# Value products of two attentions in three 16-bit parts instead of one 32-bit product

## Chip, cores and metric

The kernel runs on all 8 cores of one Trainium2 chip, each core with four of the 32 batches and all the weights, and the cores exchange nothing. The metric is the device time in microseconds of the slowest core; the median of the runs counts.

## The reference, cut to what matters

```
def _mha(q_in, k_in, v_in, wq, bq, wk, bk, wv, bv, wo, bo, mask):   # 16 heads of 16
    q, k, v = heads(q_in @ wq + bq), heads(k_in @ wk + bk), heads(v_in @ wv + bv)
    scores = einsum('bhqd,bhkd->bhqk', q, k) / 4
    scores = where(mask == 0, -1e9, scores)
    w = softmax(scores, axis=-1)
    return einsum('bhqk,bhkd->bhqd', w, v) -> (B, S, 256) @ wo + bo

a = _mha(x, x, x, s_..., tgt_mask);            x1 = _ln(x + a, ln1_g, ln1_b)     # "A"
a = _mha(x1, encoder_output, encoder_output, c_..., src_mask)
x2 = _ln(x1 + a, ln2_g, ln2_b)                                                    # "B"
f = relu(x2 @ ff_w1 + ff_b1) @ ff_w2 + ff_b2;  x3 = _ln(x2 + f, ln3_g, ln3_b)     # "C"
x = x + tanh(g_xattn) * x3
# "E": gated ffn on the layer-normed x, activations quantised to 8 bits,
# weights to -1, 0, 1:  x = x + tanh(g_ffn) * ffn(x)
```

x is (32, 128, 256) in fp32, the context has the same shape, DFF and INNER are 1024.

## The kernel before

A core works on its four batches in two groups (g = 0, 1) of two (b = 0, 1). A step is named `g:stage.what.b.part`. `Ap` and `Bp` are the projections of the first (causal, self) and second (cross) attention: `norm` is the layer norm ahead, `T` the transpose of its output, `Q`, `K`, `V` the linear layers, `inQ` and `inK` the DMAs that copy the 16-bit high and low halves of Q and K into the stacked tiles `stk`. In an attention (`A`, `B`), `smax` gives the row maxima (four steps of four heads; VectorE reduces), `M` transposes them, `scores` (two steps of eight heads) puts the transposed scores less the maximum into the one `st` tile of 1024 columns, ScalarE takes the exponential into a ring of NE = 4 slots of `e32`, and `values` multiplies the exponentials with v. v has a seventeenth column of ones for each head, so that `av` holds the sums of the softmax too. `O` transposes the divided output, `W` projects it, and `W` on VectorE and GpSimd (statistics, power, shift), `N` on ScalarE and GpSimd (scale and shift, gain and bias) make the layer norm. `C` is the feed-forward, `E` the quantised one (`GU` gate and up, `Q2` quantise, `DN` down). `set` steps prepare weights, masks and constants; `set.abs`, `mean`, `scale`, `clip` make the ternary weights.

The order of the steps on each engine is written out by hand in `ORDER`, one list for each engine, and each engine runs its list strictly in that order, waiting on semaphores. `BANK` says which of three PSUM banks (`lin_A`, `lin_B`, `lin_C`) a linear step uses; a bank is refilled when its reader before is done. Q and K already leave PSUM as 16-bit high and low parts: ScalarE writes the high part (L955), VectorE the rest (L1120). V leaves PSUM as one fp32 tile `v_all` by one VectorE copy (L560).

GpSimd (POOL) does the constants, the power of the variance (L1327), the shift (L1330), gain and bias (L1345, L1352) and nothing else in the attentions. At its start VectorE zeroes the unused upper rows of the four stacked tiles (L1044), before it waits for the constants and for x.

## Time and profile before

| | us |
|---|---|
| median of 3 runs | 217.4 (216.93 to 218.61) |
| profiled execution, own time | 218.75 |
| its span on the slowest core (core 6) | 216.8 |
| spans of the other seven cores | 212.8 to 215.2 |
| TensorE busy, core 6 | 170.9 |
| VectorE, ScalarE, GpSimd busy | 109.1, 75.1, 36.8 |

The span runs from the first to the last instruction of a core; the own time of the execution is what the runs measure. A TensorE instruction's recorded duration holds its latency, and the next one starts before it ends, so its pace is read from starts. An fp32 matmul is recorded as two load and matmul pairs.

### The profile page before, as it was taken

How to read it: one execution, taken by the hardware profiler on the slowest of the kernel's cores; microseconds unless marked ns; L12 is line 12 of the kernel's file. 1: busy time of each engine (PE TensorE's matmuls, PEld its weight loads, DVE VectorE, ACT ScalarE, POOL GpSimd, SP SyncE). 2: the span in 40 equal slices, each digit the busy share in tenths (PEclk: the TensorE clock that was granted, in tenths of full speed). 3: DMA queues.
4: the chain of work that ended last, by engine and by line, in shares of the span. 5: the costliest groups of instructions: out<-in, count | busy, mean ns of one | idle time of the engine just before them, and what ended most of it. 6: DMA issues, size and time to landing. Idle time of an engine off the chain costs nothing.

```text
span 216.8 us, 3075 instructions; the slowest of 8 cores (212.8 to 216.8 us)
## 1 busy us (share of the span) xinstructions
PE 170.9 (79%) x1152; PEld 136.0 (63%) x1154; DVE 109.1 (50%) x266; ACT 75.1 (35%) x109; POOL 36.8 (17%) x75
## 2 busy tenths in 40 slices
PE   0059899899999997669899999999577598246583
PEld 0048686699889794359788899878454266231162
DVE  6832448745462333844454684231363775633850
ACT  2142422362292820262250254211325232453442
POOL 7294000000053030400000153105320002010000
PEclk9999999999699985997557599999999999855858
DMA  6725979799800099128100000000000000000001
GB/s 120 246 91 155 140 114 120 188 242 268 144 4 2 3 162 205 20 51 190 51 3 0 2 3 2 0 0 3 0 0 0 0 3 0 24 0 24 0 0 48
DMA packets 8022, 14.25 MB, mean 66 GB/s; under 512 B 1456, under 2 KB 6214, under 8 KB 7369
## 3 DMA queue, kind: packets, MB, share of 16 engines
q1 hardware_dynamic: 7398, 13.92, 29.7%
q10 hardware_dynamic: 611, 0.15, 0.4%
q8 instruction: 9, 0.15, 0.3%
q14 instruction: 4, 0.03, 0.1%
HBM read 9.34 MB, written 0.54 MB: 46 GB/s over the span
## 4 chain that ended last, share of the span: by engine, by line
PE 65%; DVE 16%; ACT 9%; issue 5%; POOL 4%; POOLq 0%; DVEq 0%; ACTq 0%
PE av L817 15%; PE lin_C L670 10%; PE lin_A L670 7%; PE lin_B L670 6%; PE st L802 4%; PE st L804 4%; PE smax L774 3%; POOL lrs L1327 2%; DVE lst L1100 2%; ACT late L940 2%; PE st L797 2%; DVE stk_Q L1044 2%; DVE late L1230 2%; PE smax L767 1%; PE smax L770 1%
## 5 line engine op out<-in xcount | busy, mean ns | idle before, releaser
L817 PE MATMUL av<-v_all,e 128*128 128x17 f32 x256 | 34.6, 280 | 0.0
L817 PEld LDWEIGHTS av<-v_all,e 128*128 128x128 f32 x256 | 34.4, 216 | 0.3
L1327 POOL TENSOR_TENSOR lrs<-lve,neghalf 128x1 f32<-128x1 f32 (+1 forms) x14 | 8.7, 619 | 139.7 <-DVE lve L1110 139.7
L802 PE MATMUL st<-stk_Q,stk_K 128*128 128x128 f16 x128 | 19.3, 236 | 2.7 <-ACT e L970 2.7
L802 PEld LDWEIGHTS st<-stk_Q,stk_K 128*128 128x128 f16 x128 | 13.9, 109 | 3.6 <-ACT e L970 3.3
L1134 DVE TENSOR_REDUCE nm_B<-smax 128x4 f32<-128x512 f32 x16 | 10.7, 687 | 8.7 <-PE smax L774 8.5
L774 PEld LDWEIGHTS smax<-stk_K,stk_Q 128*128 128x128 f16 x128 | 11.5, 110 | 5.8 <-issue 2.8
L774 PE MATMUL smax<-stk_K,stk_Q 128*128 128x128 f16 x128 | 14.4, 243 | 0.0
L710 PE MATMUL lin_A<-ident,h 128*128 128x128 f32 x16 | 3.0, 315 | 14.1 <-ACT h L940 13.4
L970 ACT ACTIVATE e<-st,xcol 128x1024 f32<-128x1024 f32 x8 | 8.9, 1113 | 13.7 <-PE st L804 13.7
L1134 DVE TENSOR_REDUCE nm_A<-smax 128x4 f32<-128x512 f32 x16 | 10.6, 686 | 5.4 <-PE smax L774 5.1
L710 PEld LDWEIGHTS lin_A<-ident,h 128*128 128x128 f32 x16 | 2.1, 165 | 14.3 <-issue 14.2
L970 ACT ACTIVATE e<-st 128x1024 f32<-128x1024 f32 x8 | 8.2, 1020 | 7.6 <-PE st L804 7.6
L804 PE MATMUL st<-mT_B,head_row 128*128 128x128 bf16 x64 | 10.4, 254 | 0.0
L1153 DVE RECIPROCAL rsum<-av 128x16 f32<-128x16 f32 x8 | 2.1, 256 | 15.4 <-PE av L817 15.4
L804 PE MATMUL st<-mT_A,head_row 128*128 128x128 bf16 x64 | 8.9, 219 | 0.0
L770 PE MATMUL smax<-xrow,huge_row 128*128 128x512 bf16 x16 | 7.8, 488 | 1.1 <-DVE nm_B L1134 1.1
L670 PE MATMUL lin_A<-hT_C,w 128*128 128x256 f32 x32 | 8.0, 380 | 0.0
L670 PE MATMUL lin_C<-hT_C,w 128*128 128x256 f32 x32 | 8.0, 380 | 0.0
L804 PEld LDWEIGHTS st<-mT_B,head_row 128*128 128x128 bf16 x64 | 7.4, 116 | 0.2
L804 PEld LDWEIGHTS st<-mT_A,head_row 128*128 128x128 bf16 x64 | 6.3, 98 | 1.9
L767 PE MATMUL smax<-mask_add,ident_huge 128*128 128x512 bf16 x16 | 6.5, 409 | 1.0 <-DVE nm_A L1134 1.0
(235 smaller groups left out, 363.9 us busy)
## 6 DMA issues: line engine op xcount, KB each, us to landing
w<-in_ff_w SPq DMA_DIRECT2D x2, 1024.0 KB, 8.0
late<-in_pairs SPq DMA_DIRECT2D x2, 512.0 KB, 6.3
stk_Q<-qk_AQ SPq DMA_DIRECT2D x8, 128.0 KB, 4.1
stk_K<-qk_AK SPq DMA_DIRECT2D x8, 128.0 KB, 4.7
late<-in_w_gate SPq DMA_DIRECT2D x1, 1024.0 KB, 5.9
late<-in_w_up SPq DMA_DIRECT2D x1, 1024.0 KB, 8.6
late<-in_w_down SPq DMA_DIRECT2D x1, 1024.0 KB, 12.7
stk_K<-qk_BK SPq DMA_DIRECT2D x8, 128.0 KB, 7.3
```

Of the source, the lines that this page charges most:

```text
L670: mm = eng.matmul(dst, lhs(k), rhs(k), start=(start and k == 0), stop=(end and k == n_k - 1))
L710: mm = eng.transpose(bank[:, at:at + P], src[:, b, c * P:(c + 1) * P], ident[:, :])
L767: eng.matmul(bank[:, :], ident_huge[:, :], mb.unsqueeze(1).to_broadcast([P, 4, P]), start=True, stop=True)
L770: eng.matmul(bank[:, :], huge_row[:, :], xrow[:, G * g + b:G * g + b + 1, :].to_broadcast([P, 4, P]), start=True, stop=True)
L774: mm = eng.matmul(bank[:, i * P:(i + 1) * P], stk[g, "Q"][:, h, tok], stk[g, "K"][:, h, tok], start=False, stop=True, skip_group_check=True)
L797: eng.matmul(st[:, k2 * 512:(k2 + 1) * 512], ident_huge[:, :], mbT.unsqueeze(1).to_broadcast([P, 4, P]), start=True, stop=True)
L802: eng.matmul(dst, stk[st_.g, "K"][:, h, tok], stk[st_.g, "Q"][:, h, tok], start=(s == "B"), stop=False, skip_group_check=True)
L804: mm = eng.matmul(dst, head_row[:, h, :], mT[s][:, b, :], start=False, stop=True, skip_group_check=True)
L817: mm = eng.matmul(av[:, h * VA:h * VA + VA], e32[:, (n - 1) % NE, i * P:(i + 1) * P], v[s][st_.g][:, b, h, :], start=True, stop=True, skip ...
L970: eng.activation(e32[:, (n - 1) % NE, :], st[:, :], ACT.Exp, scale=SCORE, bias=mask).then_inc(st_drained, 1)
L1134: eng.tensor_reduce(nm[s][:, b, 4 * part:4 * part + 4], smax[(turn - 1) % 2][:, :].rearrange("p (h k) -> p h k", h=4), AX_X, ALU.max, nega ...
L1327: eng.tensor_tensor(lrs[n][:, a:b], lve[n][:, a:b], neghalf[:, 0:b - a], ALU.pow).then_inc(ln_rstd[n], 1)
```

## The change

The product of exponentials and values is made from 16-bit halves. v is scaled by WS = 8 and kept as `vhi` (fp16, ones column is 8 too) and `vlo` (fp16 rest): ScalarE writes the high part from PSUM and VectorE the rest, as for Q and K. The exponential is taken twice by ScalarE, into a ring of two fp32 slots `e32` and a ring of four fp16 slots `ehi`; GpSimd subtracts the two into `elo` (fp16). The value product of a head is then three accumulating matmuls: `ehi` x `vhi`, `ehi` x `vlo` (16 columns) and `elo` x `vhi`. It waits for `elo_ready`, and the score tile is free after the second exponential. The scale of 8 cancels in the division. The linear layers stay fp32.

The four memsets of the stacked tiles become steps `set.zero.0` to `3`, placed later in VectorE's order. `BANK` and all orders are new: the four values' projections move, `Bp.V` goes behind `Ap.V`, `B.M.0` and `B.scores.0.0` of group 0 stand otherwise around `1:Bp.T`, group 1's `C.F2` steps stand earlier among `E.GU`, and GpSimd gets one step for each score step. The mask scratch tiles are laid into a slot of `e32`.

The diff, cut; "..." marks what is left out, of `ORDER` above all:

```diff
-    "T": "ACT", "V": "DVE", "O": "DVE", "F0": "ACT", "F1": "DVE", "F2": "ACT", "F3": "DVE",
+    "T": "ACT", "O": "DVE", "F0": "ACT", "F1": "DVE", "F2": "ACT", "F3": "DVE",
...
-        0:Ap.T 0:Bp.V 0:Ap.Q 0:Ap.V 0:Ap.K 1:Bp.V 1:Ap.T 1:Ap.Q 1:Ap.V 1:Ap.K 0:set.bv.0 0:A.smax.0.0
-        0:A.smax.0.1 0:Bp.K 0:A.smax.0.2 0:A.smax.0.3 0:A.smax.1.0 0:A.smax.1.1 0:A.M.0 0:A.smax.1.2
-        0:A.smax.1.3 0:A.scores.0.0 0:set.bv.1 1:A.smax.0.0 0:A.M.1 0:A.scores.0.1 0:A.values.0.0
-        1:A.smax.0.1 0:A.scores.1.0 0:A.values.0.1 1:A.smax.0.2 0:A.scores.1.1 0:A.O.0 1:A.smax.0.3
...
-        0:set.mean.2 1:A.W.0 1:A.values.1.0 1:A.values.1.1 1:A.O.1 1:A.W.1 0:B.smax.0.0 0:B.smax.0.1
-        0:B.smax.0.2 0:B.smax.0.3 0:B.smax.1.0 1:Bp.T 0:B.smax.1.1 0:B.M.0 1:Bp.Q 0:B.scores.0.0
-        0:B.smax.1.2 0:B.smax.1.3 0:B.scores.0.1 0:B.values.0.0 0:B.M.1 0:B.values.0.1 0:B.scores.1.0
-        0:B.O.0 0:B.scores.1.1 1:B.smax.0.0 1:B.smax.0.1 0:B.W.0 0:B.values.1.0 1:B.smax.0.2
...
-        1:B.scores.1.1 1:B.O.0 1:B.values.1.0 1:B.W.0 0:C.T 1:B.values.1.1 0:C.F.1 0:C.F.0 0:C.F.3
-        1:B.O.1 0:C.F.2 1:B.W.1 0:C.F2.0 0:C.F2.1 1:C.T 1:C.F.0 1:C.F.3 1:C.F.1 1:C.F.2 0:E.TQ
-        0:E.GU.0.0 0:E.GU.0.1 0:E.GU.0.2 0:E.GU.0.3 0:E.GU.1.0 0:E.GU.1.1 0:E.GU.1.2 1:C.F2.0 0:E.GU.1.3
-        1:C.F2.1 0:E.DN.0.0 0:E.DN.0.1 0:E.DN.0.2 0:E.DN.1.1 0:E.DN.1.0 0:E.DN.1.2 1:E.TQ 1:E.GU.0.0
-        1:E.GU.0.2 1:E.GU.0.1 1:E.GU.0.3 1:E.GU.1.0 1:E.GU.1.1 1:E.GU.1.2 1:E.GU.1.3 1:E.DN.0.0
...
+        0:Ap.T 0:Ap.Q 0:Ap.K 0:Ap.V 0:Bp.V 1:Ap.T 1:Ap.Q 1:Bp.V 1:Ap.K 1:Ap.V 0:A.smax.0.0 0:A.smax.0.1
+        0:A.smax.0.2 0:A.smax.0.3 0:A.smax.1.0 0:set.bv.0 0:Bp.K 0:A.smax.1.1 0:A.M.0 0:A.scores.0.0
+        0:A.smax.1.2 0:set.bv.1 0:A.scores.0.1 0:A.smax.1.3 0:A.values.0.0 0:A.M.1 0:A.scores.1.0
+        1:A.smax.0.0 0:set.mean.0 1:A.smax.0.1 1:A.smax.0.2 0:A.scores.1.1 0:A.values.0.1 1:A.smax.0.3
+        1:A.smax.1.0 0:A.O.0 1:A.smax.1.1 0:A.values.1.0 0:A.W.0 1:A.smax.1.2 1:A.M.0 0:A.values.1.1
+        1:A.scores.0.0 0:A.O.1 1:A.smax.1.3 0:A.W.1 1:A.scores.0.1 1:Bp.K 1:A.M.1 1:A.scores.1.0 0:Bp.T
+        0:Bp.Q 1:A.values.0.0 1:A.values.0.1 1:A.scores.1.1 1:A.O.0 1:A.values.1.0 1:A.W.0 0:set.mean.1
+        1:A.values.1.1 0:B.smax.0.0 1:A.O.1 0:B.smax.0.1 1:A.W.1 0:B.smax.0.2 0:B.smax.0.3 0:B.smax.1.0
+        0:B.smax.1.1 0:B.M.0 0:B.smax.1.2 1:Bp.T 0:B.scores.0.0 0:set.mean.2 1:Bp.Q 0:B.scores.0.1
+        0:B.smax.1.3 0:B.M.1 0:B.values.0.0 0:B.scores.1.0 0:B.values.0.1 0:B.scores.1.1 1:B.smax.0.0
+        1:B.smax.0.1 0:B.O.0 1:B.smax.0.2 0:B.values.1.0 1:B.smax.0.3 1:B.smax.1.0 0:B.W.0 1:B.M.0
...
+        1:B.M.1 0:B.W.1 1:B.scores.1.0 1:B.values.0.0 1:B.values.0.1 1:B.O.0 1:B.scores.1.1 1:B.W.0
+        0:C.T 1:B.values.1.0 0:C.F.0 0:C.F.3 1:B.values.1.1 0:C.F.1 1:B.O.1 0:C.F.2 1:B.W.1 0:C.F2.0
+        0:C.F2.1 1:C.T 1:C.F.3 1:C.F.0 1:C.F.2 1:C.F.1 0:E.TQ 0:E.GU.0.0 0:E.GU.0.2 0:E.GU.0.1
+        0:E.GU.0.3 0:E.GU.1.0 1:C.F2.0 0:E.GU.1.1 0:E.GU.1.2 1:C.F2.1 0:E.DN.0.1 0:E.GU.1.3 0:E.DN.0.0
+        0:E.DN.0.2 0:E.DN.1.1 0:E.DN.1.0 0:E.DN.1.2 1:E.TQ 1:E.GU.0.0 1:E.GU.0.1 1:E.GU.0.2 1:E.GU.0.3
+        1:E.GU.1.0 1:E.GU.1.3 1:E.GU.1.2 1:E.GU.1.1 1:E.DN.0.1 1:E.DN.0.0 1:E.DN.0.2 1:E.DN.1.0
...
+        0:set.w.0 0:Ap.norm 0:Ap.T 0:set.w.1 0:Ap.Q 0:Ap.K 0:Ap.V 0:set.w.4 1:Ap.norm 0:Bp.V 1:Ap.T
+        0:set.w.5 1:Bp.V 1:Ap.Q 1:Ap.K 1:Ap.V 0:set.bv.0 0:A.M.0 0:set.bv.1 0:A.scores.0.0
+        0:A.scores.0.1 0:A.M.1 0:Bp.K 0:set.abs.0 0:A.scores.1.0 0:A.scores.1.1 0:set.abs.1 1:A.M.0
+        1:A.scores.0.0 0:A.N.0 1:A.scores.0.1 0:A.N.1 1:Bp.K 1:A.M.1 0:Bp.T 0:set.gate 1:A.scores.1.0
+        0:Bp.Q 0:set.abs.2 1:A.scores.1.1 0:set.scale.0 1:A.N.0 1:A.N.1 0:B.M.0 1:Bp.T 0:set.scale.1
...
-        0:Ap.norm 0:set.w.0 0:set.rows 1:Ap.norm 0:set.w.1 0:Bp.V 0:Ap.Q 0:Ap.V 1:Bp.V 0:Ap.K 0:set.w.5
-        1:Ap.Q 0:set.mask 1:Ap.K 0:A.smax.0.0 0:set.bv.0 0:A.smax.0.1 1:Ap.V 0:A.smax.0.2 0:A.smax.0.3
...
+        0:Ap.norm 0:set.rows 0:set.w.1 0:set.w.0 0:set.mask 0:set.zero.0 0:Ap.Q 1:Ap.norm 0:set.w.5
+        0:Ap.K 0:Ap.V 0:Bp.V 0:set.zero.1 1:Ap.Q 0:set.zero.2 0:set.w.4 1:Ap.K 0:A.smax.0.0 0:A.smax.0.1
+        1:Bp.V 0:A.smax.0.2 0:set.zero.3 0:A.smax.0.3 0:A.smax.1.0 1:Ap.V 0:A.smax.1.1 0:set.bv.0
...
-        0:set.const 0:Ap.norm 0:set.heads 0:set.spread 1:Ap.norm 0:A.W.0 0:A.N.0 0:A.W.1 0:A.N.1 1:A.W.0
-        1:A.N.0 1:A.W.1 1:A.N.1 0:B.W.0 0:B.N.0 0:B.W.1 0:B.N.1 1:B.W.0 1:B.W.1 1:B.N.0 1:B.N.1
-        0:C.stats 0:E.norm 1:C.stats 1:E.norm
+        0:set.const 0:Ap.norm 0:set.spread 0:set.heads 1:Ap.norm 0:A.scores.0.0 0:A.scores.0.1
+        0:A.scores.1.0 0:A.scores.1.1 0:A.W.0 0:A.N.0 0:A.W.1 0:A.N.1 1:A.scores.0.0 1:A.scores.0.1
+        1:A.scores.1.0 1:A.scores.1.1 1:A.W.0 1:A.N.0 1:A.W.1 1:A.N.1 0:B.scores.0.0 0:B.scores.0.1
+        0:B.scores.1.0 0:B.scores.1.1 0:B.W.0 1:B.scores.0.0 1:B.scores.0.1 0:B.N.0 0:B.W.1
+        1:B.scores.1.0 0:B.N.1 1:B.W.0 1:B.scores.1.1 1:B.W.1 1:B.N.0 1:B.N.1 0:C.stats 0:E.norm
+        1:C.stats 1:E.norm
...
-        0:set.load.6 0:set.load.x 0:set.rows 0:set.load.2 0:set.load.cx 0:set.load.4 0:Ap.inQ 0:Ap.inK
...
+        0:set.load.2 0:set.rows 0:set.load.x 0:set.load.6 0:set.load.4 0:set.load.cx 0:Ap.inQ 0:Ap.inK
+        1:Ap.inQ 0:set.load.10 1:Ap.inK 0:set.bv.0 0:set.bv.1 0:set.load.11 0:set.load.ln 0:Bp.inK
...
-    if step[0] in ("Ap", "Bp") and step[1] in ("K", "Q"):
+    if step[0] in ("Ap", "Bp") and step[1] in ("K", "Q", "V"):
...
-        v_all = sb("v_all", [P, 2 * NG * G * NH, VA], F32)
-        v = {s: [v_all[:, (NG * i + g) * G * NH:(NG * i + g + 1) * G * NH, :].rearrange("p (b h) o -> p b h o", b=G)
-                 for g in range(NG)] for i, s in enumerate("AB")}
+        vhi_all = sb("vhi_all", [P, 2 * NG * G * NH, VA], F16)
+        vhi = {s: [vhi_all[:, (NG * i + g) * G * NH:(NG * i + g + 1) * G * NH, :].rearrange("p (b h) o -> p b h o", b=G)
+                   for g in range(NG)] for i, s in enumerate("AB")}
+        vlo = {s: [sb(f"vlo_{s}{g}", [P, G, NH, DH], F16) for g in range(NG)] for s in "AB"}
         nm = {s: sb(f"nm_{s}", [P, G, NH], F32) for s in "AB"}
         nm2 = {s: sb(f"nm2_{s}", [P, G, P], BF16) for s in "AB"}
         mT = {s: sb(f"mT_{s}", [P, G, P], BF16) for s in "AB"}
-        e32 = sb("e32", [P, NE, 1024], F32)
+        e32 = sb("e32", [P, 2, 1024], F32)
+        ehi = sb("ehi", [P, NE, 1024], F16)
+        elo = sb("elo", [P, NE, 1024], F16)
...
-                eng.wait_ge(st_drained, n)
+                eng.wait_ge(elo_ready, n)
                 for i in range(8):
                     h = 8 * hf + i
-                    mm = eng.matmul(av[:, h * VA:h * VA + VA], e32[:, (n - 1) % NE, i * P:(i + 1) * P],
-                                    v[s][st_.g][:, b, h, :], start=True, stop=True, skip_group_check=True)
+                    dst = av[:, h * VA:h * VA + VA]
+                    high_e, low_e = ehi[:, (n - 1) % NE, i * P:(i + 1) * P], elo[:, (n - 1) % NE, i * P:(i + 1) * P]
+                    eng.matmul(dst, high_e, vhi[s][st_.g][:, b, h, :], start=True, stop=False, skip_group_check=True)
+                    eng.matmul(av[:, h * VA:h * VA + DH], high_e, vlo[s][st_.g][:, b, h, :], start=False, stop=False,
+                               skip_group_check=True)
+                    mm = eng.matmul(dst, low_e, vhi[s][st_.g][:, b, h, :], start=False, stop=True, skip_group_check=True)
...
+                if name == "V":
+                    eng.activation(vhi[s][g][:, :, :, 0:DH].rearrange("p b h d -> p (b h) d"),
+                                   bank[:, :].rearrange("p (n d) -> p n d", d=DH), ACT.Copy, scale=WS).then_inc(high[s], 1)
+                elif name in ("Q", "K"):
...
-                    wait(eng, av_filled, n - NE)
+                    wait(eng, elo_ready, n - 2)
                     if (s, g, b, hf) == ("B", 0, 0, 0):
                         eng.wait_ge(u_dve, 6)
                     mask = xcol[:, G * g + b:G * g + b + 1] if s == "B" else 0.0
-                    eng.activation(e32[:, (n - 1) % NE, :], st[:, :], ACT.Exp, scale=SCORE, bias=mask).then_inc(st_drained, 1)
+                    eng.activation(e32[:, (n - 1) % 2, :], st[:, :], ACT.Exp, scale=SCORE, bias=mask)
+                    wait(eng, av_filled, n - NE)
+                    eng.activation(ehi[:, (n - 1) % NE, :], st[:, :], ACT.Exp, scale=SCORE, bias=mask).then_inc(st_drained, 1)
                 elif what == "M":
...
-            for g in range(NG):
-                for t in "QK":
-                    eng.memset(stk[g, t][QROWS:P, :, :].rearrange("p h n -> p (h n)").bitcast(F32), 0.0).then_inc(u_zero, 1)
...
+                elif what == "zero":
+                    eng.memset(stk[n // 2, "QK"[n % 2]][QROWS:P, :, :].rearrange("p h n -> p (h n)").bitcast(F32),
+                               0.0).then_inc(u_zero, 1)
...
+                if name == "V":
+                    eng.wait_ge(high[s], st_.high_value(st_.step))
+                    eng.scalar_tensor_tensor(vlo[s][g][:, :, :, :].rearrange("p b h d -> p (b h) d"),
+                                             bank[:, :].rearrange("p (n d) -> p n d", d=DH), WS,
+                                             vhi[s][g][:, :, :, 0:DH].rearrange("p b h d -> p (b h) d"), ALU.mult,
+                                             ALU.subtract).then_inc(drain, 1)
+                elif name in ("Q", "K"):
...
-                    eng.memset(v_all[:, :, DH:VA].rearrange("p n o -> p (n o)"), 1.0).then_inc(u_heads, 1)
+                    eng.memset(vhi_all[:, :, DH:VA].rearrange("p n o -> p (n o)"), WS).then_inc(u_heads, 1)
...
+                if what == "scores":
+                    k = count("scores", g, st_.step)
+                    eng.wait_ge(st_drained, k)
+                    wait(eng, av_filled, k - NE)
+                    eng.tensor_tensor(elo[:, (k - 1) % NE, :], e32[:, (k - 1) % 2, :], ehi[:, (k - 1) % NE, :],
+                                      ALU.subtract).then_inc(elo_ready, 1)
+                elif what == "W":
```

## Rows read from the trace of the kernel before

**Rows 1.** stretches of core 6 (last: core 7): PE, PEld, DVE, ACT, POOL busy, clock

```profile
36.00:56.00 20.00, 18.99 (x196) 16.07 (x195) 11.17 (x28) 7.03 (x9) 0.00 (x0) 0.98 0.89 222
...
81.50:97.70 16.20, 10.80 (x79) 7.46 (x80) 9.12 (x22) 4.96 (x6) 2.31 (x5) 0.86 0.46 90
97.70:136.00 38.30, 37.52 (x308) 34.27 (x309) 21.13 (x47) 12.30 (x14) 5.90 (x9) 0.73 0.14 36
...
97.70:136.00 38.30, 37.41 (x332) 33.99 (x333) 21.97 (x50) 13.20 (x16) 6.35 (x10) 0.87 0.13 36
```

**Rows 2.** the page's costliest groups

```profile
L817 PE MATMUL av<-v_all,e 128*128 128x17 f32 x256 | 34.6, 280 | 0.0
...
L970 ACT ACTIVATE e<-st 128x1024 f32<-128x1024 f32 x8 | 8.2, 1020 | 7.6 <-PE st L804 7.6
```

**Rows 3.** timeline around 44 us: start, duration, engine, line, operands

```profile
43.96 0.22 PE L804 MATMUL st<-mT_A,head_row 128*128 128x128 bf16 x1
...
44.07 0.22 PE L804 MATMUL st<-mT_A,head_row 128*128 128x128 bf16 x1
...
44.30 1.87 PEld L817 LDWEIGHTS av<-v_all,e 128*128 128x128 f32 x16
44.35 1.91 PE L817 MATMUL av<-v_all,e 128*128 128x17 f32 x16
```

**Rows 4.** the chain that ended last: start, duration, what

```profile
44.51 1.75 PE av L817 x16
...
81.47 0.27 DVE rsum L1153
```

**Rows 5.** timeline from 97.66 us, two loads and a matmul

```profile
97.66 0.10 PEld L802 LDWEIGHTS st<-stk_Q,stk_K 128*128 128x128 f16 x1 [2.08 <-ACT e L970]
97.67 0.23 PE L802 MATMUL st<-stk_Q,stk_K 128*128 128x128 f16 x1 [1.90 <-ACT e L970]
97.68 0.10 PEld L804 LDWEIGHTS st<-mT_B,head_row 128*128 128x128 bf16 x1
```

**Rows 6.** groups by line and shape, whole span, GpSimd and one VectorE

```profile
L1327 POOL TENSOR_TENSOR lrs<-lve,neghalf 128x1 f32<-128x1 f32 x8 | 4.4, 552 | 104.1 <-DVE lve L1110 104.1
...
L1345 POOL TENSOR_TENSOR res_A<-res_A,ln_all 128x256 f32<-128x256 f32 x4 | 2.9, 725 | 2.9 <-ACT res_A L940 2.9
...
L1308 POOL CAST head_row<-head_pair 128x1024 bf16<-128x1024 f32 x2 | 2.1, 1057 | 0.1
...
L1304 POOL TENSOR_TENSOR head_pair<-ident 32x16 f32<-32x16 f32 x1 | 0.2, 208 | 0.1
...
L1089 DVE TENSOR_SCALAR wdT<-late 128x2048 bf16<-128x2048 f32 x1 | 1.8, 1791 | 0.0
```

**Rows 7.** GpSimd's line L1352: min, median and max in ns

```profile
L1352 POOL TENSOR_TENSOR h<-res_B,ln_all x4: 722/722/1586, 127.2 to 153.1; 128x256 f32<-128x256 f32 x4
```

**Rows 8.** timeline of TensorE at three marks

```profile
40.28 0.38 PE L797 MATMUL st<-mask_add,ident_huge 128*128 128x512 bf16 x1
...
93.83 0.22 PE L802 MATMUL st<-stk_Q,stk_K 128*128 128x128 f16 x1
...
133.92 0.60 PE L710 MATMUL lin_B<-ident,h 128*128 128x128 f32 x4
```

**Rows 9.** timeline of VectorE from the start

```profile
7.64 1.76 DVE L1044 MEMSET stk_K<- 64x2048 f32 x1 [0.37 <-issue]
9.44 0.75 DVE L1100 BATCH_NORM_STATS2 lst<-x 128x6 f32<-128x256 f32 x2
```

**Rows 10.** DMA issues of the first microsecond

```profile
x<-in_x SPq DMA_DIRECT2D x1, 256.0 KB, 3.3
```

**Rows 11.** timeline of GpSimd from the start

```profile
2.62 2.45 POOL L1290 MEMSET brows<- 128x2816 f16 x1
```

**Rows 12.** timeline of TensorE, first work and near the end

```profile
13.42 1.09 PE L710 MATMUL lin_A<-ident,h 128*128 128x128 f32 x4 [13.42 <-ACT h L940]
...
177.41 0.28 PE L682 MATMUL lin_C<-brows,level 128*128 128x256 f16 x1
```

93 lines of the change are left out of this document (39 added, 54 removed).

## The prediction

> **What bounds the kernel now.** I read the spans of the cores first: core 6 is the slowest with 216.8 us, the others have 212.8 to 215.2. The profiled execution took 218.75 us as a whole, 1.35 us over the median of the three runs (217.4); a saving on its span is therefore taken off 217.4.
>
> The page's totals have TensorE busy for 79% of the span, the others for 50% and less. Such a mean hides stages, so I read the stretches [rows 1]. In the first attention (36 to 81.5 us) and the second (97.7 to 136) the matrix engine is busy nearly all the time (18.99 of 20.0, 37.52 of 38.3): there its queue is the bound. Before, between (10.80 of 16.2) and after them it waits on chains. Core 7 did 332 matmul records in the second attention at a mean clock of 0.87, core 6 only 308 in the same time at 0.73: what core 6 has over the others is lost there, to the clock.
>
> Last I read who costs most in the bound stages. It is the value products: 34.6 us in 256 records, which are 16 blocks of 8 heads with two records a head [rows 2]. One block is 16 loads in 1.87 us with the last one's latency [rows 3]; in the chain that ended last a block at full clock takes 1.75 us, 0.109 us a record [rows 4].
>
> **The value products.** Removed: 16 blocks of 1.75 us. Added: 16 blocks of 24 pairs, a 16-bit load of 128 columns and a matmul of 17 (or 16) columns. No such pair is in the trace. Upper bound: the 16-bit pairs of the scores, load of 128 and matmul of 128, stand 0.055 us apart (two of them from 43.96 to 44.07) [rows 3], so 24 cost 1.32 us. Lower bound: two 16-bit loads start 0.02 us apart where nothing holds them (97.66 and 97.68) [rows 5], so 24 cost 0.48 us. I take 1.25 us, near the top, since the upper row is a sustained pace and the lower a single pair. Saved: 0.5 us a block, 8 us in 16 blocks at full clock (6.9 to 20.3 by the bounds), if TensorE stays the bound. It doesn't quite.
>
> The first 16-bit load of [rows 5] is followed by its matmul 0.01 us later, an fp32 load by its own only 0.05 us later [rows 3]. The Trainium skill (TensorE: Matmul & The Clock Gate, section Weight-path perf modes) says that a 16-bit load of 128 columns is read in four chunks at once and an fp32 one is not; by that rule the trace agrees. The page's figure of some 40 ns a matmul in that mode (for fp8) would make a block 0.96 us, an estimate.
>
> **What the values now wait for.** Before: one exponential, 1.02 us [rows 2]. After: ScalarE takes it twice, 2.04 us, before the score tile is free, and then GpSimd subtracts over 1024 columns. That subtraction isn't in the trace. A two-input operation of GpSimd takes 725 ns for 256 columns and 208 ns for 16 [rows 6], 2.15 ns a column, so 725 + 768 x 2.15 = 2.4 us. Lower bound: its one-input cast of 1024 columns, 1057 ns [rows 6]. Upper bound: the one 256-column operation that took 1586 ns where its twins took 722 [rows 7], beside a VectorE pass over a weight of 1791 ns [rows 6]; at that factor of 2.2 a block costs 5.2 us. I take 2.4, since the other seven of these operations took 722 to 728. From the last score matmul to the first value matmul it is then 2.05 + 2.4 + 0.15 for signals = 4.6 us, against 1.1 now.
>
> GpSimd gets 16 x 2.4 = 38 us beside its layer norms (power 0.55, gain and bias 0.73 each [rows 6] and a short shift: 2.3 us for each of 8 batches, 18 us): 57 us in some 85. ScalarE gets 16 more exponentials, 17 us, and four copies of values. Neither is the bound by its sum. By their order they can be: the layer norms on GpSimd now stand in one queue with the subtractions.
>
> I walked the new queues step by step with these durations. **First attention**: the values of a block now stand behind 2 to 4 us of other TensorE work, so most waits are short: 0.9 us ahead of the second scores, 0.7 ahead of the first values, 0.8 where the score tile is held by a pass of ScalarE over a weight. The large one is at the turn to group 1: its first subtraction is queued behind the second layer norm of group 0, whose normalize on ScalarE stands behind two pairs of exponentials; the first values of group 1 start 8 us after their scores. Bp.K, Bp.T and Bp.Q, 4.4 us of TensorE work, fill half of that. A wait of some 2 us stands ahead of the last value block. From the first scores (40.28) to the end of the values (81.47) [rows 4, 8] it is 41.2 us now; the walk gives 44, so **+2.8 us**: 4 us saved in products (8 blocks), 7 lost in waits.
>
> **Turn to the second attention.** Now 12.3 us go from the end of the values (81.47) to the first scores of B at 93.83 [rows 4, 8]: transposed output, projection, layer norm, 1:Bp.T, and only behind it M.0, 1:Bp.Q (2 us) and the scores. The new order puts M.0 ahead of 1:Bp.T and the scores ahead of 1:Bp.Q; they still wait for 1:Bp.T: 7.5 us of chain, then 0.5. **-4.3 us**.
>
> **Second attention.** Now 40.1 us from there to the transposes of C at 133.92 [rows 8]. The walk gives 34 at full clock, with TensorE waiting for subtractions for a fifth of it. Core 6 had the clock at 0.73 and lost some 3.5 us by it [rows 1]; I expect as much again, 4, so 38. **-2.1 us**.
>
> **The start.** VectorE opens with four memsets of 1.76 us and starts the first statistics at 9.44 us [rows 9]. x had landed at 0.73 + 3.3 = 4.0 us [rows 10], and the constants that VectorE waits for were done at 5.07 (2.62 + 2.45) [rows 11]. With the memsets later the chain of statistics, power, normalize and first transposes (13.42 [rows 12]) starts at 5.2: 4.2 us earlier. Bp.V, which now fills the wait for hT, moves behind Ap.V and its load with it; the split of the bias rows and its round trip of DMAs come 4 us earlier as well, and don't hold Ap.Q. Group 1's x is loaded behind the rows on SP's queue (issue near 9.4, landing near 15): 1:Ap.T can't start before 20, and TensorE has Ap.Q, Ap.K, Ap.V and Bp.V until then. The memsets return between other work of VectorE; only the last, zero.3, stands between score maxima, where Bp.K on TensorE covers it; without that cover it costs its 1.76 us. First scores at 35.8 instead of 40.28: **-4.5 us** (bounds -2.5 and -5).
>
> **The end.** From C.T on the work is unchanged. C.F2.1 of group 1 stands behind GU.1.3 until 177.41 now [rows 12] and ahead of it afterwards: it can end 2 us earlier, but its apply on VectorE goes behind Q2.1: **-1.6 us** (0 to -2.5). The other orders and banks I cost at nothing, between +1 and -1: they change no duration, and the chain there stays normalize, quantise, transpose.
>
> **Sum**: -4.5 + 2.8 - 4.3 - 2.1 - 1.6 = -9.7 us. Span 207.1, own time 209.1; against the median of the runs 207.7. I give **208**.
>
> **Rivals.**
> 1. The 16-bit pair is much cheaper than 0.055 us (towards 0.03). Another 0.6 us a block, 9.6 us in all; half is eaten by waits: 203 to 205. For it: the lower bound of [rows 5]. Against: sustained pairs are never closer than 0.055. Chance 0.2.
> 2. The chain of exponential, exponential, subtraction sets the pace in both attentions: they give back all, and start, turn and end keep half of theirs: 211 to 215. For it: 4.6 us from scores to values, one score tile, one queue for subtractions and layer norms. Against: the order puts other work between. Chance 0.17.
> 3. Slower: GpSimd and VectorE slow each other as in [rows 7]. With p us a subtraction GpSimd needs 16 p + 18 us and becomes the bound when that passes the 85 us of TensorE, at p = 4.2; at the upper bound of 5.2 it is 101 us, 16 over, less what start, turn and end gain: 220 to 226. Against: most VectorE work there reads PSUM, and the passes over weights are few. The Trainium skill (GPSIMD Engine Reference, section Specifications) names a shared SBUF interface on which GpSimd contends with two-input and two-port VectorE work; by that rule the trace agrees. Chance 0.10.
> 4. Nothing: TensorE idles more, its clock falls as at core 6 (0.73 against 0.87 [rows 1]) and eats what is left of the gain: 215 to 219. Chance 0.08.
>
> **How the numbers follow.** Forecast 0.45 (205 to 211), rival 1 0.2, rival 2 0.17, rival 3 0.10, rival 4 0.08. The low end is 202 (rival 1 with its bound), the high end 217 (through rival 2 and half of 4). Within 1%, about what a measurement of this kernel can tell from no change, is 215.2 to 219.6. Faster: 0.45 + 0.2 + 0.14 = 0.79; slower: 0.1; same: the rest, 0.11.
>
> **What would show it.** First statistics near 5.2 us and first transposes near 9.2. Value pairs every 0.05 us, a block of 1.2 to 1.3 us. Subtractions near 2.4 us; over 3.5 is rival 3. Waits of TensorE's values on GpSimd of 6 to 12 us in all, the largest at the turn to group 1; over 20 is rival 2. First scores of B near 88, transposes of C near 126. The prediction is wrong if the clock in the attentions moves by more than 0.1, if x or weights land later because SP's queue waits at the rows, or if the two exponentials delay more than the values (the layer norms of group 0 above all).

## The result, and the profile after

The kernel after takes **220.7 us** (median of 4 runs, 220.47 to 221.9) against 217.5 for the kernel before in the same series: the ratio is 1.015, interval [1.0098, 1.0208]. The forecast was 208, range 202 to 217. It is wrong in its sign. The profiled execution took 220.52 us, its slowest core (4) has a span of 218.4, the others 215.5 to 217.3.

From the page of the profile: totals, the shares of the chain that ended last, and the costliest groups (busy us, mean ns, idle time ahead and its releaser).

```profile
PE 156.8 (72%) x1282; PEld 114.6 (52%) x1282; DVE 111.2 (51%) x266; ACT 92.0 (42%) x129; POOL 71.2 (33%) x91
...
PE 38%; DVE 22%; issue 12%; POOL 12%; ACT 11%; DMA 2%; POOLq 0%; SPq 0%; DVEq 0%; ACTq 0%
...
L1361 POOL TENSOR_TENSOR elo<-e,ehi 128x1024 f16<-128x1024 f32 x16 | 35.0, 2189 | 46.9 <-ACT ehi L984 46.0
...
L824 PE MATMUL av<-vhi_all,ehi 128*128 128x17 f16 x128 | 11.3, 173 | 3.9 <-POOL elo L1361 3.9
...
L827 PE MATMUL av<-vhi_all,elo 128*128 128x17 f16 x128 | 11.1, 172 | 0.0
```

TensorE is busy for 14.1 us less (170.9 before, on core 6) and the program is 3 us longer. All of TensorE's gain and more went into waits: its share of the ending chain is 38%, where it was 65%. GpSimd's work doubled (36.8 to 71.2 us).

A value pair is where the forecast missed first. Timeline of TensorE, core 4, start and duration:

```profile
48.40 0.17 PE L824 MATMUL av<-vhi_all,ehi 128*128 128x17 f16 x1 [0.36 <-POOL elo L1361]
48.42 0.17 PE L825 MATMUL av<-vlo_A,ehi 128*128 128x16 f16 x1
48.45 0.17 PE L827 MATMUL av<-vhi_all,elo 128*128 128x17 f16 x1
48.47 0.17 PE L824 MATMUL av<-vhi_all,ehi 128*128 128x17 f16 x1
```

Load and matmul together go every 0.025 us, not every 0.05; a block of 24 takes 0.63 us where 1.75 stood [rows 4] and 1.25 was forecast.

The stretches of core 4 (PE, PEld, DVE, ACT, POOL busy with their counts; then the clock) are cut at the marks of the prediction, so they answer to [rows 1]:

```profile
42.60:84.30 41.70, 33.31 (x443) 25.78 (x444) 18.58 (x47) 27.46 (x36) 21.48 (x16) 0.96 0.44 105
84.30:94.60 10.30, 8.10 (x48) 5.14 (x46) 8.19 (x25) 1.48 (x3) 4.53 (x8) 0.67 1.03 180
94.60:134.20 39.60, 26.63 (x355) 21.98 (x352) 24.49 (x55) 23.46 (x25) 20.35 (x15) 0.83 0.12 26
```

Before, TensorE was busy 18.99 of 20 us in the first attention and 37.5 of 38.3 in the second. Now it is idle for 8.4 us of the first and 13 of the second, and neither attention is shorter.

Core 6 of before took 40.1 us for the second attention [rows 8], its neighbours less, so I compare medians over the eight cores. A mark is the first instruction of its kind on a core: "first scores" the first into the score tile, "A" from there to the last row sums of the first attention, "turn" from there to the first scores of B, "B" from there to the transposes of C, "rest" from there to the end.

```
                     time   first scores    A    turn     B    rest
before              217.5       40.7      40.8   12.4   35.5   83.8
after               220.7       42.3      41.1   10.3   39.3   84.2
change, measured                +1.6      +0.3   -2.1   +3.8   +0.4
change, forecast    (-9.7)      -4.5      +2.8   -4.3   -2.1   -1.6
```

The columns are differences between the medians of two marks, so that they add up to the median span (213.3 and 217.2 us), and the cores do not agree to better than a microsecond or two. Much of that is TensorE's granted clock. Core 1 and core 4 of the kernel after, the same two stretches:

```profile
61.00:64.00 3.00, 3.00 (x54) 2.49 (x53) 2.20 (x8) 0.35 (x2) 0.82 (x2) 1.00 0.79 251
136.00:139.00 3.00, 3.00 (x17) 2.41 (x16) 0.00 (x0) 1.20 (x2) 2.23 (x2) 1.00 0.00 0
```

```profile
61.00:64.00 3.00, 3.00 (x37) 2.08 (x37) 2.04 (x8) 0.28 (x1) 0.65 (x2) 0.50 0.79 200
136.00:139.00 3.00, 3.00 (x9) 2.15 (x8) 0.00 (x0) 0.00 (x0) 1.23 (x1) 0.50 0.00 0
```

Core 4 was granted the lower level (0.50, which is 1.2 GHz) from 60.8 to 64.2 us, core 1 the upper (2.4 GHz). From the first scores to 60 us the two cores start every TensorE instruction at the same distance, to 0.02 us; then core 4 falls 1.39 us behind and stays there. So the first attention lasts 40.4 us on the three cores without such a stretch (1, 6, 7) and 41.8 on the other five; the median of the eight lengths is 41.8, against 40.8 before. In the rest it is the same: the stretch from 135.9 to 139.3 us costs core 4 1.6 us by its end, and the cores without one there (1 and 3) need 81.5 and 82.4 us, the other six 84.2 to 84.3, where the kernel before needs 83.8 on most cores and has no stretch of this kind between 124 and 151 us. What made the clock fall on one core and not on another isn't shown. The second attention is not of this kind: at a clock of 0.87 it takes 38.8 to 39.5 us (cores 0, 2, 3, 5), at 0.86 before 35.5.

**The start.** The chain that ended last, from the first statistics (start, duration, what):

```profile
5.10 0.75 DVE lst L1114 x2
...
7.52 3.65 DMA brow<-e
11.25 1.56 DMA brows<-brow
12.86 1.91 POOL brows_qk L1338
14.82 0.40 PE lin_C L683
...
22.25 0.60 ACT vhi_all L963
22.85 0.54 ACT w_BQ L924
23.39 0.98 ACT h L949 x2
24.37 0.14 issue
24.51 0.65 PE lin_A L715 x4
```

The statistics start at 5.10 as forecast (9.44 before [rows 9]), the first transposes at 9.6. From there the gain is lost: Ap.Q stands in its bank until the bias rows have gone to DRAM, back, and through GpSimd, at 14.82. Group 1's normalize stands on ScalarE behind a V copy and w_BQ, so its transposes come at 24.51, only 0.6 us before those of core 6 in the kernel before (at the medians 24.2 against 25.6). And the memsets are back where they cost most, on VectorE among the maxima:

```profile
18.41 0.74 DVE L1114 BATCH_NORM_STATS2 lst<-x 128x6 f32<-128x256 f32 x2
...
32.16 1.76 DVE L1072 MEMSET stk_Q<- 64x2048 f32 x1 [0.48 <-issue]
...
37.81 1.76 DVE L1072 MEMSET stk_K<- 64x2048 f32 x1 [0.48 <-issue]
```

**The turn.** GpSimd's queue around the change to group 1:

```profile
71.28 0.72 POOL L1371 TENSOR_TENSOR res_A<-res_A,ln_all 128x256 f32<-128x256 f32 x1 [1.09 <-ACT res_A L949]
72.08 0.73 POOL L1378 TENSOR_TENSOR h<-res_A,ln_all 128x256 f32<-128x256 f32 x1
72.77 6.37 POOL L1361 TENSOR_TENSOR elo<-e,ehi 128x1024 f16<-128x1024 f32 x3
81.36 2.13 POOL L1361 TENSOR_TENSOR elo<-e,ehi 128x1024 f16<-128x1024 f32 x1 [2.21 <-ACT ehi L984]
```

As the prediction said, group 1's first subtractions lie behind the second layer norm of group 0. The first exponentials of group 1 had ended at 67.2. ScalarE held its third pair of exponentials back by 0.33 us for the first of these subtractions; TensorE, which had Bp.K, Bp.T and Bp.Q to do, did not wait for GpSimd ahead of group 1's first values (76.61). Its largest wait for GpSimd, 2.15 us, stands ahead of the last value block, at 83.54.

**The second attention.** TensorE's waits there, and VectorE and GpSimd at the place of the largest:

```profile
PE lin_B L789 <- DVE nm_B L1164: 5.5, 2, 4.3
PE st L807 <- ACT ehi L984: 2.7, 2, 1.6
PE av L824 <- POOL elo L1361: 1.4, 1, 1.4
```

```profile
117.73 1.22 DVE L1102 TENSOR_SCALAR late<-late 128x2048 f32<-128x2048 f32 x1
118.98 3.04 DVE L1103 TENSOR_SCALAR wdT<-late 128x2048 bf16<-128x2048 f32 x1
121.94 0.41 DVE L565 COPY oT_B<-lin_B 128x256 f32<-128x256 f32 x1
122.27 1.27 DVE L1154 TENSOR_REDUCE nm_B<-smax 128x4 f32<-128x512 f32 x2
```

```profile
118.42 2.52 POOL L1361 TENSOR_TENSOR elo<-e,ehi 128x1024 f16<-128x1024 f32 x1 [1.44 <-ACT ehi L984]
121.69 2.30 POOL L1361 TENSOR_TENSOR elo<-e,ehi 128x1024 f16<-128x1024 f32 x1 [0.76 <-ACT ehi L984]
```

The values wait little for GpSimd (1.4 us). The maxima of the last batch wait for VectorE: set.clip.2 stands ahead of them, and its second pass takes 3.04 us (1.79 before [rows 6]), because it starts while a subtraction of GpSimd runs and ends 1.1 us after that one (118.42 + 2.52 = 120.94, 118.98 + 3.04 = 122.02). In e5 below, which has no subtractions, the same pass takes 1.23 us in the same place of the queue.

### The profile page after: what moved, and what is told of

It is laid out like the page before. It is cut to its first block, busy times and chain, and to the rows that moved or that the text cites. A ratio compares the mean times of both kernels' runs of the same rounds, so it can differ in the third digit from the quotient of the medians.

```text
span 218.4 us, 3382 instructions; the slowest of 8 cores (215.5 to 218.4 us)
## 1 busy us (share of the span) xinstructions
PE 156.8 (72%) x1282; PEld 114.6 (52%) x1282; DVE 111.2 (51%) x266; ACT 92.0 (42%) x129; POOL 71.2 (33%) x91
## 4 chain that ended last, share of the span: by engine, by line
PE 38%; DVE 22%; issue 12%; POOL 12%; ACT 11%; DMA 2%; POOLq 0%; SPq 0%; DVEq 0%; ACTq 0%
PE lin_A L675 7%; PE lin_B L675 6%; POOL elo L1361 6%; PE lin_C L675 6%; DVE lst L1114 2%; PE st L807 2%; PE st L809 2%; ACT ehi L984 2%; ACT e L982 2%; DMA brow<-e 2%; DVE late L1255 2%; DVE late L1250 2%; ACT late L949 2%; DVE nm_A L1154 1%; DVE nm_B L1154 1%
## 5 line engine op out<-in xcount | busy, mean ns | idle before, releaser
L1361 POOL TENSOR_TENSOR elo<-e,ehi 128x1024 f16<-128x1024 f32 x16 | 35.0, 2189 | 46.9 <-ACT ehi L984 46.0
L807 PEld LDWEIGHTS st<-stk_Q,stk_K 128*128 128x128 f16 x128 | 13.3, 105 | 4.6 <-ACT ehi L984 3.2
L824 PE MATMUL av<-vhi_all,ehi 128*128 128x17 f16 x128 | 11.3, 173 | 3.9 <-POOL elo L1361 3.9
L824 PEld LDWEIGHTS av<-vhi_all,ehi 128*128 128x128 f16 x128 | 10.4, 99 | 4.5 <-POOL elo L1361 3.8
L715 PE MATMUL lin_A<-ident,h 128*128 128x128 f32 x16 | 3.0, 317 | 13.1 <-ACT h L949 10.1
L827 PE MATMUL av<-vhi_all,elo 128*128 128x17 f16 x128 | 11.1, 172 | 0.0
L827 PEld LDWEIGHTS av<-vhi_all,elo 128*128 128x128 f16 x128 | 10.1, 97 | 0.0
L675 PE MATMUL lin_C<-hT_C,w 128*128 128x256 f32 x32 | 9.6, 437 | 0.0
L809 PE MATMUL st<-mT_B,head_row 128*128 128x128 bf16 x64 | 9.6, 242 | 0.0
L984 ACT ACTIVATE ehi<-st,xcol 128x1024 f16<-128x1024 f32 x8 | 8.9, 1111 | 0.0
L802 PE MATMUL st<-mask_add,ident_huge 128*128 128x512 bf16 x16 | 6.3, 396 | 3.1 <-ACT mT_A L989 1.8
```

What stands on the lines that cost most here:

```text
L675: mm = eng.matmul(dst, lhs(k), rhs(k), start=(start and k == 0), stop=(end and k == n_k - 1))
L802: eng.matmul(st[:, k2 * 512:(k2 + 1) * 512], ident_huge[:, :], mbT.unsqueeze(1).to_broadcast([P, 4, P]), start=True, stop=True)
L807: eng.matmul(dst, stk[st_.g, "K"][:, h, tok], stk[st_.g, "Q"][:, h, tok], start=(s == "B"), stop=False, skip_group_check=True)
L809: mm = eng.matmul(dst, head_row[:, h, :], mT[s][:, b, :], start=False, stop=True, skip_group_check=True)
L824: eng.matmul(dst, high_e, vhi[s][st_.g][:, b, h, :], start=True, stop=False, skip_group_check=True)
L827: mm = eng.matmul(dst, low_e, vhi[s][st_.g][:, b, h, :], start=False, stop=True, skip_group_check=True)
```

## The experiments

Sixteen kernels ran; the ratio is to the kernel before, with its interval. Marks are core medians as above; as there, a stage can differ by 1 to 2 us by the clock alone. The trace of e10 is of an execution of 218.2 us, 1.7 over its median.

```
                                      time   ratio            first sc.   A    turn    B    rest
e1  old, memsets on GpSimd           215.05  [0.986, 0.992]     37.4    40.3   12.4   36.5  83.0
e2  new, memsets on GpSimd           217.45  [0.999, 1.005]     40.6    40.4   10.3   39.6  82.5
e3  new, one exponential             207.46  [0.947, 0.963]     42.1    33.6   12.1   31.4  82.1
e4  new, clip.2 later                218.22  [1.002, 1.009]     42.1    41.6   10.3   37.6  82.7
e5  new, no subtraction              210.58  [0.964, 0.972]     41.3    35.8   11.3   35.5  82.6
e16 new, no third product            216.10  [0.991, 1.000]     42.0    38.0   10.3   39.4  83.1
e6  old arithmetic, new orders       227.93  [1.045, 1.062]     39.2    46.8   10.2   43.0  83.8
e7  new arithmetic, old orders       233.69  [1.070, 1.079]     37.3    50.1   12.2   41.0  88.7
e8  new, e2 and e4 together          215.10  [0.986, 0.993]     40.9    40.4   10.3   38.2  82.6
e9  e8, start queues                 217.43  [0.998, 1.007]     40.9    41.8   10.3   37.5  82.5
e10 e8, subtractions on VectorE      216.49  [0.992, 1.000]     40.6    40.7    9.9   39.5  82.8
e11 e8, turn on GpSimd               215.81  [0.993, 0.999]     40.4    40.8   10.3   37.9  82.6
e12 e8, score tile freed early       212.61  [0.977, 0.980]     40.7    38.7   10.2   36.8  82.1
e13 e9, group 1's Bp.V early         213.34  [0.979, 0.982]     38.1    40.6   10.3   37.5  82.8
e14 e12 and e13 together             210.54  [0.966, 0.969]     38.1    38.7   10.2   36.7  82.2
e15 e12, subtractions on VectorE     217.91  [0.998, 1.004]     40.8    40.7   10.2   39.5  82.9
```

**The memsets (e1, e2).** The four memsets leave VectorE and stand on GpSimd behind the second power, each behind its own signal:

```
 POOL: ... 1:Ap.norm
+0:set.zero.0 0:set.zero.1 0:set.zero.2 0:set.zero.3
 DVE (e2): -0:set.zero.0 ... -0:set.zero.3; (e1) the loop ahead of the first statistics goes
```

> The kernel before, with nothing changed but the four memsets: they go from the head of VectorE's list to GpSimd, behind its layer-norm step of group 1. Theory 1 (the start gain is real and only lost by the new orders): the first statistics start at 5.1 us and the whole program gains their 4.2 us, about 213.3. Theory 2 (the start is held by DMAs: bias rows, weights, second x): the first transposes come at 9.5 us but TensorE then waits for rows and x, and 0 to 2 us are left, 215.5 to 217.5.

> The changed kernel with its four memsets on GpSimd instead of between VectorE's work. Theory 1 (the memsets on VectorE delay the low halves of K and the score maxima): the first scores come at 39 to 40 us instead of 42.6 and the time falls by 2.5 to 3.5 us, to about 217.5. Theory 2 (TensorE waits for bank turns and for the stacked DMAs anyway): less than 1 us.

In the kernel before it is worth 2.3 us (first scores 40.7 to 37.4), between the two theories; in the kernel after 3.3 us, as the first theory said. Of these, 1.7 us are the start (first scores 42.3 to 40.6). Most of the others lie at the end (84.2 to 82.5), where seven of e2's eight cores lack the stretch at the lower clock. So the step "memsets later" is a gain by itself if they go to an idle queue; put back between VectorE's low halves and maxima it is a loss. Even so the new start is 3.2 us behind the old one (40.6 against 37.4).

**The arithmetic, taken apart (e3, e5, e16).** e16 leaves out the third product only; e5 the subtraction too; e3 the second exponential too. None of the three computes the low part's share of the output.

```
-mm = eng.matmul(dst, low_e, vhi...)                                      e16, e5, e3
-eng.tensor_tensor(elo..., e32..., ehi..., ALU.subtract)                  e5, e3
-eng.activation(e32[:, (n - 1) % 2, :], st[:, :], ACT.Exp, ...)           e3
```

> The changed kernel without the low part of the exponentials: one exponential straight to fp16, no subtraction on GpSimd, two products a head (high x high, high x low of v), so the values wait for one exponential alone. Left out is the product with the low part. Theory 1 (exponential, exponential, subtraction set the pace of both attentions): the 92 us from the first scores to the transposes of C fall by 10 us or more, about 210. Theory 2 (score maxima, layer norms and VectorE's order set it): they fall by less than 4 us, above 216.5.

> The kernel after with both exponentials kept but no subtraction on GpSimd and no product with the low part (left out: the low part of the exponentials). In the earlier run that also dropped the second exponential, the attentions took 33.6 and 31.4 us instead of 41.1 and 39.3, and the time was 207.5 us. Theory 1 (the subtraction, its 2.2 us and its queue shared with the layer norms, is most of the chain): attentions near 35 and 33 us, 209 to 211 us. Theory 2 (the second exponential, 1 us a block ahead of a free score tile, is most of it): attentions near 39 and 37 us, 215 to 217 us. Theory 3 (it is TensorE's own third product of 8 pairs a block, 0.2 us a block, and not the chain): then this run is as fast as the one with one exponential, 207 to 208 us.

> The kernel after, 220.7 us, with only the third product left out (high values times low part of the exponentials): both exponentials, the 16 subtractions and the wait of the values for them stay. TensorE has 128 pairs less at 0.026 us, 3.4 us. Theory 1 (the attentions are held by the chain through ScalarE and GpSimd): most of the 3.4 us lie in waits, 219 to 220.7 us. Theory 2 (TensorE still sets the pace): 216.5 to 217.5 us, and the subtraction itself costs only the rest, some 6 us.

The times fall 220.7, 216.1, 210.6, 207.5: 4.6 us with 128 pairs of TensorE, 5.5 with the subtractions, 3.1 with the second exponentials. By stage, A loses 3.1, 2.2, 2.2 and B 0, 3.9, 4.1 us. So no single engine holds the attentions. In the first TensorE still counts: 2.4 us between cores at the full clock (40.4 to 38.0; the other 0.7 of the 3.1 is the clock), where its 64 pairs take 1.6 at 0.025; what the remaining 0.8 is stays open. In the second all of it is chain. e3 and e5 met the first theory of their expectations (chain; the subtraction is most of it), e16 came out just under the second: the product counts too, and the subtraction itself is 5.5 of the 10.1 us.

**Orders against arithmetic (e6, e7).** e6 has the old value products under the new queues and banks, e7 the new ones under the old queues, memsets on GpSimd.

```
e6: BANK, ORDER of after in the kernel before; without POOL scores.*, without ACT *.V
e7: BANK, ORDER of before in the kernel after; ACT + *.V; POOL from 0:A.scores.0.0 as after
```

> The kernel before (values as one 32-bit product, one exponential, no subtraction) under the orders and banks of the kernel after, memsets on VectorE where the new order has them. Only the arithmetic of the values differs from the kernel after. Theory 1 (arithmetic and orders each cost about what they bring: TensorE's 14 us saved are lost to the chain): start as after (first scores 42 us), attentions near 41 us each as TensorE is the bound again, 217 to 221 us. Theory 2 (the 16-bit values themselves made it slower, the new orders are a gain): 211 to 215 us. Theory 3 (the orders made it slower and the arithmetic is a gain): 223 to 228 us.

> The arithmetic of the kernel after under the queues and banks of the kernel before; the four memsets on GpSimd behind the second power, the high parts of V on ScalarE at their old places among the evacuations, and GpSimd's queue from the first scores on as in the kernel after. Compared with the old arithmetic in the same queues (215.05 us; first scores 37.4, attentions 40.3 and 36.5 us). Theory 1 (the chain exponential, exponential, subtraction takes back what TensorE gains; the old order has values right behind their scores, so it is worse off than the new one): first scores near 37.5, attentions 43 to 46 and 40 to 42 us, 219 to 224 us. Theory 2 (the chain is hidden well enough and the loss was the start of the new orders): attentions 38 to 40 and 36 us, 211 to 215 us.

Each half alone is a loss: the new orders under the old arithmetic cost 10.5 us, the new arithmetic under the old orders 18.6 (against e1, which has its memsets in the same place); together (e2 against e1) it is 2.4. e6 met its third theory, e7 went past its first. In e7 the values stand right behind their scores, and TensorE waits for the subtractions up to 7.1 us at a time, against 3.9 us in three waits in the kernel after (core 7, whole span: total, times, longest):

```profile
PE av L825 <- POOL elo L1368: 24.4, 11, 7.1
```

In e6 TensorE is the bound again, as the stretch from 41 to 88 us of core 0 shows:

```profile
41.00:88.00 47.00, 44.29 (x378) 38.18 (x377) 16.61 (x47) 20.15 (x27) 4.56 (x8) 0.89 0.59 123
```

A part of either loss is the clock. In e6 the first attention takes 43.3 us on the two cores at a clock of 0.98 there (2 and 6) and 49.1 on core 5 at 0.86; the mean record of a value product is 274 ns on the former and 297 on the latter, and 280 in [rows 2]. In e7 the clock in the first attention is 0.82 to 0.90, with 0.95 to 1.00 in the kernel after. So what the queues alone cost under the old arithmetic isn't the whole 10.5 us; the sign is not in doubt, since 43.3 us are 2.5 more than the kernel before needs at 0.94.

The difference between e6 and after, 7.2 us, is what the new arithmetic brings under orders made for it; I had given 4 and 6 us to the two attentions and no price to the orders.

**The rounding pass (e4, e8).** VectorE takes set.clip.2 behind the last maxima; e8 has both repairs.

```
 DVE: ... 0:B.values.1.1 -0:set.clip.2 0:B.O.1 1:B.smax.1.2 1:B.smax.1.3 +0:set.clip.2 0:set.scales
```

> The changed kernel with VectorE's last pair of passes over a ternary weight (set.clip.2) moved from behind the values of 0:B to behind the last score maxima of group 1, where it stood before the change. Theory 1 (the 4.3 us that these two passes take, the second slowed by GpSimd from 1.8 to 3.0 us, are the 4.3 us that TensorE waits for 1:B.M.1): 3 to 4 us less, about 217. Theory 2 (the next wait, 0:B.W.1 with its layer norm or the scores' exponentials, takes their place): less than 1.5 us.

> The kernel after with both single repairs together: memsets on GpSimd behind the second power, and the third weight's rounding pass on VectorE behind the last maxima of the second attention. Alone they gave 3.3 us and 2.5 us against the kernel after (217.45 and 218.2 against 220.7). If the losses lie in different stages and add up: 214.5 to 215.5 us, first scores near 40.6, second attention near 37.6 us. If they overlap, because a stage that ends early only makes a later one wait: 216.5 to 217.5 us.

B falls from 39.3 to 37.6 us, the time by 2.5 (3 to 4 were expected); with the memsets 5.6 (220.7 to 215.1), as the first theory of e8 said. Each acts in a stage of its own, but either alone also shows the 1.6 us at the end that hang on the clock, so the sum of the times is in part luck. In e4 the second pass still takes 3.04 us; it stands where nobody waits for it.

**What paces the attentions (e10, e11, e12, e15).** e10 and e15 move all subtractions to VectorE. e11 puts group 1's first one ahead of a layer norm. e12 frees the score tile after one exponential:

```
-eng.activation(e32, st, ACT.Exp, ...)
+eng.activation(e32, st, ACT.Exp, ...).then_inc(st_drained, 1)
-eng.activation(ehi, st, ACT.Exp, ...).then_inc(st_drained, 1)
+eng.activation(ehi, e32, ACT.Copy).then_inc(ehi_ready, 1)
e11, POOL: 0:A.W.0 +1:A.scores.0.0 +0:A.W.1 0:A.N.0 -0:A.W.1 0:A.N.1 -1:A.scores.0.0 1:A.scores.0.1
```

> The kernel with both single repairs (215.1 us; attentions 40.4 and 38.2 us), and all 16 subtractions on VectorE instead of GpSimd, each put behind the work of VectorE that is done when its second exponential ends. In the trace of the kernel after each subtraction on GpSimd takes 2.13 us or more, the layer norms wait in its queue, and a 16-column subtraction of VectorE that starts beside one takes 2.03 us instead of 0.17. Theory 1 (GpSimd's rate and queue set the pace): a subtraction takes 1.1 to 1.3 us on VectorE, attentions near 37 and 35 us, 208 to 211 us. Theory 2 (the second exponential and ScalarE's queue set it): a microsecond at most, 214 to 215 us. Theory 3 (VectorE's queue fills: 16 x 1.2 = 19 us more ahead of maxima): 217 to 221 us.

> The kernel with both single repairs (215.1 us; first attention 40.4 us), and in GpSimd's queue the first subtraction of group 1 stands ahead of the layer norm of the first batch of group 0, where GpSimd idles for 2 us, not behind both layer norms. In that kernel the third exponential of group 1 waits until 72.2 us for the subtraction that ends then. Theory 1 (the queue of GpSimd at the turn holds the first attention): first attention 38.5 to 39.5 us, time 213.5 to 214.3 us. Theory 2 (the transposes of the second attention's input, 0.4 to 1 us later by this, take it back): 215 to 216 us.

> The kernel with both single repairs (215.1 us; attentions 40.4 and 38.2 us), where the 16-bit high part is a copy of the first exponential's 32-bit result and not a second exponential of the score tile; the score tile is free after the first. ScalarE has as many operations of the same size, GpSimd and TensorE the same work. Theory 1 (the one score tile is the chain: score matmuls 1.8 us and two exponentials 2.1 us, then the next block): a turn of that loop falls from about 4.1 to 3.0 us, attentions near 36 to 37 and 34 to 35 us, 207 to 210 us. Theory 2 (ScalarE's or GpSimd's queue is the chain): attentions within 1 us of 40.4 and 38.2, 214 to 216 us.

> The kernel with both single repairs, the score tile freed early, and the 16 subtractions on VectorE (1.29 us each there, 2.19 us on GpSimd). With the score tile as the chain, faster subtractions gave nothing (216.5 against 215.1 us). If the chain of subtractions is next in line once the tile is freed: 2 to 4 us below the run with the tile freed and subtractions on GpSimd. If VectorE's queue, with 20.6 us of subtractions ahead of the maxima, is next: 1 to 3 us above it.

A subtraction takes 1.29 us on VectorE (e10, core 3; busy and mean), and nothing is won:

```profile
L1153 DVE TENSOR_TENSOR elo<-e,ehi 128x1024 f16<-128x1024 f32 x16 | 20.6, 1290 | 7.3 <-ACT ehi L984 7.3
```

It costs 1.4 us against e8, and 5.3 with the tile freed (e15 against e12; 1 to 3 were expected if VectorE's queue was next): the 20.6 us stand in the queue of the maxima, for which TensorE waits 5.3 us in the second attention of e15, 4.1 in e12 and 3.1 in e8 (the slowest core of each). Freeing the tile gives 2.5 us, 1.7 and 1.4 in the two attentions (2.0 in the first between cores at the full clock); 5 to 8 us were expected if it was the chain, about none if it wasn't. The score tile is thus a part of the chain, not the chain. e11 is 0.7 us slower than e8, about the spread of their runs: group 1's third exponential no longer waits, but the first attention doesn't end earlier (40.8 against 40.4).

**The start (e9, e13) and the best (e14).**

```
e9:  SP: load.6 load.x rows load.2 load.cx load.4; Bp.V ahead of Ap.Q on PE, ACT, DVE
     DVE: 1:Ap.norm behind set.w.0; ACT: 1:Ap.norm behind 0:Ap.Q
e13: and 1:Bp.V ahead of 1:Ap.T on PE, ACT
```

> The kernel with both single repairs (memsets on GpSimd, the last rounding pass later: 215.1 us, first scores 40.9, transposes of group 1 at 24.2) and the start queues changed back in three places: SP loads w_BVO and group 1's x ahead of the bias rows; Bp.V stands ahead of Ap.Q on TensorE, ScalarE and VectorE; group 1's statistics and normalize stand ahead of Ap.Q's low part and right behind its high part. Theory 1 (what is left of the start's loss is the wait for the bias rows with nothing beside it, and group 1's layer norm queued behind other work): transposes of group 1 near 22, first scores 37.5 to 38.5, time 212 to 213 us. Theory 2 (the loss there is TensorE's work and the clock, not the queues): first scores stay at 40 to 41, time 214.5 to 215.5 us.

> The kernel with the start queues changed (217.4 us; transposes of group 1 at 22.5, first maxima 33.3, first scores 40.9), and besides Bp.V of group 1 ahead of group 1's transposes on TensorE and ScalarE, in TensorE's idle time there. Theory 1 (Bp.V between group 1's Ap.Q and Ap.K at the low clock is what delays K's copies into the stack, and with them the maxima): from the transposes of group 1 to the first maxima 8 to 9 us instead of 10.8, first scores near 38.7, 215 to 215.7 us. Theory 2 (the transfers into the stack, 4 to 6.6 us each beside the weight loads, set the first maxima): first scores stay within 0.7 us of 40.9, 216.7 to 217.8 us.

> Both of the last two edits in one kernel: start queues with group 1's Bp.V early, and the score tile freed after the first exponential. If the score tile paces the attentions and the start's rest is Bp.V: 206 to 208.5 us, the best of all. If only one of the two holds, as that one alone, plus or minus 1 us.

e9 missed both its theories: group 1's transposes come at 22.5 instead of 24.2, the first scores at 40.9 as in e8, and the time is 2.3 us longer (0.9 in the profiled executions, 216.6 and 215.7). The queues did what was asked of them, and the clock took it back. The same stretch of e9 and of e8, core 1:

```profile
24.50:27.50 3.00, 3.00 (x10) 2.08 (x8) 0.00 (x0) 0.00 (x0) 2.90 (x2) 0.50 0.77 77
```

```profile
24.50:27.50 3.00, 2.77 (x14) 2.34 (x15) 0.00 (x0) 0.62 (x2) 2.94 (x2) 1.00 0.74 73
```

On all eight cores of e9 the clock is at its lower level for 3.4 us or more around group 1's Ap.Q, on none of e8. From those transposes to the first scores e9 takes 18.4 us (19.6 on core 4, where the stretch is longer), e8 16.7 on every core: the 1.7 us that were won. The 1.4 us in the first attention are a second such stretch, from 58.3 to 61.7 us on core 1; the cores 3 and 6, without it, have the 40.4 us of e8.

e13 shows what else held the first scores. Between group 1's Ap.Q and Ap.K stood its Bp.V, 1.7 us of TensorE ahead of the copies of K that the maxima wait for. It is the same in the kernel after (timeline of TensorE, core 4):

```profile
27.94 1.89 PE L675 MATMUL lin_B<-w_BVO,cx 128*128 128x256 f32 x8
29.67 1.03 PE L675 MATMUL lin_A<-hT_A,w_AK 128*128 128x256 f32 x4
```

Four products of Ap.K take 1.03 us there and in e9, the pace of the upper level; in e9 it was Ap.Q that ran at the lower one (four products in 1.92 us, core 1), and Bp.V hardly, except on core 4. My expectation's "at the low clock" was wrong for Bp.V. With Bp.V moved the first scores are at 38.1 and the time at 213.3, 4.1 us under e9 and past the first theory. Six of its cores have no stretch at the lower clock there and take 14.7 us from the transposes to the first scores, the two that have one (1 and 7) 16.4. So of the 3.7 us between e9 and e13 on this way 2.0 are Bp.V and 1.7 the clock.

e14 is the best version: **210.5 us**, ratio 0.968 [0.966, 0.969] to the kernel before, and 4.6% under the kernel after, though 206 to 208.5 were expected if both ideas held. e12 gave 2.5 us on e8 and e13 1.8; e14 is 4.6 us under e8, so within the spread they add up.

## Why the prediction was wrong

**The value products: the mechanism held, the size missed.** I took 1.25 us a block, from the pace of pairs with 128 columns; it is 0.63. The measured pace is near the lower bound (0.48 us a block), which I had set aside because it was "a single pair". The Trainium skill (TensorE: Matmul & The Clock Gate, section "Wait — 56ns, not 53.3ns?") says that starts of matmuls are never closer than about 25 ns however few the columns; by that rule the trace agrees, 0.025 us. By the blocks TensorE was thus given 18 us (16 times 1.12), 10 more than I forecast; its busy time fell by 14.1. That would be rival 1, had TensorE stayed the bound.

**What the values wait for: right in kind, wrong in its reach.** Two exponentials of 1.02 us and a subtraction of 2.19 (forecast 2.4) are as forecast. At the turn to group 1 its first values do start late, 13.3 us after their scores on core 4 (8 forecast), but TensorE had other steps until then and did not wait for them; the wait of some 2 us ahead of the last value block came (2.15). TensorE's values wait directly for GpSimd 3.9 us in all, below the 6 to 12 forecast. But I priced little beside that wait. The chain also holds the score tile, which the walk of the first attention had at 0.8 us (e12: 2.5 us in both), and VectorE and ScalarE behind it, as e3, e5 and e16 show. The first attention came out at +0.3 us (+1.0 by the median of the cores' lengths) where +2.8 was forecast, and not for the reasons given: 9 us saved in 8 blocks (1.75 to 0.63) where I had 4, and all of it lost again where I had 7 lost.

**The second attention** was forecast 2.1 us shorter and is 3.8 longer. First, I started from core 6, whose 40.1 us are 4.6 more than the median core took, and set 4 us for the clock beside a walk of 34. The 38 us so reached lie only 1.3 under the measured 39.3; the change lies 5.9 off. Second, I walked it with TensorE "waiting for subtractions for a fifth of it". It waits for a third, and of these 13 us only 1.4 are for subtractions. Named causes: set.clip.2 ahead of the last maxima, 1.7 us of B (e4), a pass slowed beside GpSimd that I had costed at nothing among "the other orders"; the tile, 1.4 us (e12).

**The start** is the largest miss, 6.1 us. First statistics and first transposes came on time, and my chain ended there. "The memsets return between other work of VectorE": three of them don't, and they cost 1.7 us at the first scores (e2; 3.3 in the time). "1:Ap.T can't start before 20, and TensorE has work until then": it started at 24.5, behind a normalize that stood in ScalarE's queue behind other copies, and then Ap.K behind Bp.V (e13: 2.0 us). And 35.8 was too early for any of these kernels: the best, e1, has 37.4. The bias rows with their trip of 5.2 us do hold Ap.Q in the new order, by 1.42 us of TensorE's time ahead of 14.82 (I had said "don't hold").

**The turn** gave 2.1 of 4.3 us. The new order did put the scores ahead of 1:Bp.Q. But from the row sums to the normalized input it is 9.7 us (84.34 to 93.99), 8.8 in the kernel before, and I had taken 7.5, which was 1.3 too little for either order. The 0.9 us more is VectorE: it takes the residual and statistics of the first batch ahead of the transposed output of the second, 84.97 to 86.86.

```profile
84.34 0.27 DVE rsum L1173
...
84.97 0.43 DVE res_A L1185
...
86.86 0.34 DVE oT_A L565
...
93.27 0.72 POOL h L1378
```

**The end** was forecast at -1.6 and is +0.4. With the new queues and new arithmetic the other kernels have 82.1 to 83.1 us there, against 83.8 in the kernel before and on most cores of e1 with the old queues: about 1.3 us are won. In the kernel after, a stretch at the lower clock behind the transposes of C takes them back on six cores of eight; the other two have 81.5 and 82.4. So the gain is there where the clock leaves it alone, and the term that I lacked is the clock's. That it comes from the moved C.F2 isn't shown: no run moves that step by itself, and e6, with the new orders and the old arithmetic, has 83.8.

**The rivals.** Rival 2 (exponential, exponential, subtraction pace both attentions) is the mechanism: "they give back all". Its price missed because it let start, turn and end keep half of their gains: the turn kept half, the start and the end none. The sign I gave for it did not show: over 20 us of waits of the values on GpSimd, and there are 3.9, since the chain makes TensorE wait in other places. Rival 3's factor of 2.2 didn't come: subtractions took 2.1 to 2.5 us. But the contention it names is in the trace, mostly on VectorE's side, and it is sharper than I had thought (below). Rival 4, the clock, is true of the end and of five cores in the first attention, not of the second (0.83 to 0.87 on most cores, 0.86 before).

What stays open: the forecast lies 12.7 us under the measurement, and the edits of e2, e8, e12 and e13 together take back 10.2 us (memsets 3.3, rounding pass 2.3, start queues 1.8 to 2.1, tile 2.5 to 2.8, by the steps 220.7, 217.45, 215.1, and 210.5). That says what these places cost in time, not that the forecast would have been right without them: the tile was in its walk in part, and the first two steps hold some of the clock. Which share of the new orders' price is the clock's was not settled. Nor was it tried to keep the subtractions away from VectorE's two-input operations.

## What to carry to other kernels

When a change takes work from the bound engine, price the loop that the freed engine will run into, whole: how long a tile is held, by how many readers, and which queue each of them shares; the direct wait is a part of it. An order is fitted to its durations: the same queues cost 10 us with the old products (e6) and win 16 with the new ones (e2 against e7), so "the other orders cost nothing" is never a free term. Start a stage's forecast from the median core, not from the slowest. And before a difference of 1 to 2 us in a stage is put down to an edit, look at the granted clock of each core in that stage.

## What the hardware showed

**One small operation blocked for a whole big one.** VectorE's 16-column subtraction of the maxima's low part takes 0.17 us. Once on every core, eight times of 64, it starts 0.13 us after a subtraction of GpSimd and ends with it:

```profile
57.80 2.03 DVE L1164 TENSOR_TENSOR nm_A<-nm_A 128x16 bf16<-128x16 f32 x1
```

```profile
57.67 2.13 POOL L1361 TENSOR_TENSOR elo<-e,ehi 128x1024 f16<-128x1024 f32 x1 [1.40 <-ACT ehi L984]
```

The 2 us are not free: the copy of the transposed output stands behind it on VectorE, and TensorE waits 1.4 us for that copy; in e5 and e10, with no subtraction on GpSimd, 0.2 us. Operations of VectorE that read PSUM ran beside subtractions without harm: the maxima of 512 columns took at most 0.694 us in 72 overlaps, and up to 0.693 in the 184 others. The Trainium skill (SBUF — State Buffer, section "SBUF: two separate sides") says that a VectorE operation with two SBUF inputs and a GpSimd operation that reads SBUF lock a shared pair of ports for the whole instruction, first come, first served; by that rule the trace agrees: 57.67 + 2.13 is 59.80, and 57.80 + 2.03 is 59.83. So the cost isn't a factor on both engines, as rival 3 had it, but a wait until the other's end, and it falls on whoever starts second. GpSimd can be the one: in e4 (core 4) a subtraction starts at 120.83, 0.01 us after a pass of VectorE over a weight of 1.22 us, and takes 3.19 us in place of 2.13.

**A short stretch at the lower clock** costs what it covers. 3.4 us at 0.50 lengthened the first attention by 1.39 us, the way from group 1's transposes to the first scores by 1.7 and the end by 1.6, with TensorE busy throughout; and cores of one run, at the same instruction and the same distances until then, had it or not.

**16-bit pairs of few columns** go every 0.025 us, load and matmul together, half of the 0.055 us of pairs with 128 columns [rows 3]; three of them are cheaper than one 32-bit product of 17 columns (0.076 against 0.219 us).
